# Incoming-edge counts in a two-layer graph attention kernel: 11 tiles a turn in 89 turns instead of 8 in 125, with the tiles' rows and columns made once in front of the first turn

**Profiler page.** The page is one execution under the profiler, slowest core; times in us unless marked ns, Lnnn a source line. Parts: engine busy times, 40 slices in busy tenths (PEclk is TensorE's granted clock), DMA queues, the critical chain, the costliest instruction groups (busy, mean ns, idle before and its releaser), DMA issues.

```text
span 7231.1 us, 129429 instructions
## 1 busy us (share of the span) xinstructions
PE 4827.4 (67%) x28090; PEld 3649.9 (50%) x28090; DVE 4588.6 (63%) x13753; ACT 3649.9 (50%) x9870; POOL 5036.3 (70%) x5319
## 2 busy tenths in 40 slices
PE   4677777777777777777777665665666665656655
PEld 3455555555555555555555434444444544445442
DVE  4677777777777777777777543565565565555645
ACT  2444444444444444444444444665666556556544
POOL 1777777777777777777777417777777777777750
PEclk8555555555555555555555555575575675665765
DMA  4222222222222222222222232222222222232223
GB/s 121 52 57 56 54 56 56 56 55 55 56 56 56 54 56 56 56 54 56 56 56 55 47 84 61 50 63 63 53 61 62 59 59 59 63 70 49 62 43 103
DMA packets 371096, 433.11 MB, mean 60 GB/s; under 512 B 202648, under 2 KB 269098, under 8 KB 369523
## 3 DMA queue, kind: packets, MB, share of 16 engines
q0 software_dynamic: 169600, 268.99, 18.7%
q1 hardware_dynamic: 197705, 153.87, 7.8%
q10 hardware_dynamic: 3250, 4.80, 0.2%
HBM read 350.77 MB, written 77.53 MB: 59 GB/s over the span
## 4 chain that ended last, share of the span: by engine, by line
POOL 69%; issue 23%; PE 4%; DMA 2%; SPq 1%; DVE 1%; POOLq 0%; ACT 0%; DVEq 0%; ACTq 0%
POOL big L684 69%; PE bank L1252 1%; PE bank L1020 1%; DMA y_d<-room 1%; DMA room<-y_d 0%; PE bank L1085 0%; DMA out_dram<-room 0%; PE bank L1253 0%; SPq L416 0%; PE bank L1249 0%; PE bank L1264 0%; SPq L427 0%; DMA t_int<-dst_pad 0%; DMA table<-zeros 0%; DMA room<-in_x_dram 0%
## 5 line engine op out<-in xcount | busy, mean ns | idle before, releaser
L684 POOL DMA_INDIRECT big<-table,c_idx x5300 | 5020.8, 947 | 1974.0 <-issue 1614.8
L773 ACT ACTIVATE side<-bank 64x512 bf16<-64x512 f32 (+1 forms) x1484 | 798.7, 538 | 2080.3 <-PE bank L1050 1995.2
L1085 PE MATMUL bank<-room,big 128*98 128x64 f32 x10600 | 1824.8, 352 | 5.5 <-ACT big L761 5.0
L1085 PEld LDWEIGHTS bank<-room,big 128*98 128x98 f32 x10600 | 1740.2, 266 | 18.9 <-ACT big L761 5.1
L761 ACT ACTIVATE big<-big,c_w 128x97 f32<-128x97 f32 x5300 | 1515.2, 366 | 0.1
L1050 PE MATMUL bank<-ident,room 128*64 128x128 f32 x5300 | 1350.8, 400 | 129.9 <-ACT side L773 77.4
L1112 PE MATMUL bank<-arena 128*125 128x250 bf16 x2000 | 658.8, 433 | 482.4 <-DVE arena L1443 348.7
L1050 PEld LDWEIGHTS bank<-ident,room 128*64 128x64 f32 x5300 | 774.9, 164 | 329.3 <-issue 168.2
L1171 PE MATMUL bank<-ident,c_v 128*25 128x128 f32 x212 | 86.9, 410 | 1180.6 <-DVE c_v L1550 1180.6
L1443 DVE TENSOR_TENSOR arena<-bank,arena 125x500 f32 x1000 | 678.7, 679 | 212.6 <-DVE arena L1443 75.7
L1171 PEld LDWEIGHTS bank<-ident,c_v 128*25 128x25 f32 x212 | 24.9, 117 | 1200.6 <-DVE c_v L1550 1150.4
(11 more groups left out here) (248 smaller groups left out, 6047.0 us busy)
## 6 DMA issues: line engine op xcount, KB each, us to landing
big<-table,c_idx POOLq DMA_INDIRECT x5300
counts_d<-arena SPq DMA_DIRECT2D x125, 390.6 KB
big<-table SPq DMA_DIRECT2D x125, 193.4 KB
a_win<-table SPq DMA_DIRECT2D x1060, 0.5 KB
arena<-counts_d SPq DMA_DIRECT2D x5, 3125.0 KB
room<-y_d SPq DMA_DIRECT2D x75, 187.5 KB, 2.4
t_int<-dst_pad SPq DMA_DIRECT2D x636, 12.5 KB
table<-room SPq DMA_DIRECT2D x50, 193.4 KB
```

What stands on the lines that cost most here:

```text
L684: pool.indirect_dma_start(rows[:, r, t, :], None, table, bass.IndirectOffsetOnAxis(ap=c_idx[:, r, t:t + 1], axis=0)).then_inc(ring["gather ...
L773: act.activation(onehot_t[0:W, k % TURN_BUFS, 0:n * P], psX[0:W, 0:n * P], ACT.Copy).then_inc(s["onehot_copied"], 1)
L1085: last = pe.matmul(bank_sum[PAIR[r]][0:SUMS, k * W:(k + 1) * W], rows[:, r, t, 0:SUMS], onehot[:, r, t, :], start=(t % GT == 0), stop=(t % ...
```

**Timings so far.**

| | value |
|---|---|
| median of 3 runs | 7233.9 us (7233.77 to 7237.39) |
| the profiled execution's own time | 7233.11 us |
| its span in the profile | 7231.1 us |
| GpSimd busy | 5036.3 us (70%) |
| TensorE busy, weight loads | 4827.4 us (67%), 3649.9 us (50%) |
| VectorE busy | 4588.6 us (63%) |
| ScalarE busy | 3649.9 us (50%) |
| share of the chain that ended last | GpSimd 69%, issue 23%, TensorE 4% |

**Computes.**

```python
def _gat_conv(x, src, dst, W, a_src, a_dst, b, n_nodes):
    h = x @ W.T
    alpha_s = h @ a_src
    alpha_d = h @ a_dst
    e = _leaky(alpha_s[src] + alpha_d[dst], NEG_SLOPE_ATT)
    m = jax.ops.segment_max(e, dst, num_segments=n_nodes)
    ex = jnp.exp(e - m[dst])
    z = jax.ops.segment_sum(ex, dst, num_segments=n_nodes)
    alpha = ex / z[dst]
    msg = h[src] * alpha[:, None]
    return jax.ops.segment_sum(msg, dst, num_segments=n_nodes) + b
...
h = jnp.maximum(_layernorm(x, axis=-1), 0.0)
# self loops are added to src and dst
h = _gat_conv(h, src, dst, W1, att_src1, att_dst1, b1, N)
h = _leaky(_graph_norm(h, gn_weight, gn_bias, gn_mean_scale), NEG_SLOPE_ACT)
h = _gat_conv(h, src, dst, W2, att_src2, att_dst2, b2, N)
h = _graph_norm(h, gn_weight, gn_bias, gn_mean_scale)
return x + _leaky(h + residual, NEG_SLOPE_ACT)
```

**Modification.** Layer 0 builds the counts from 11 tiles a turn in its first 89 turns (89 x 11 = 979 tiles, before 125 x 8 = 1000), and the last 36 turns build none. Each bin buffer spans 40 targets instead of 32. The indices of 1000 tiles are loaded in two DMAs, worked on by VectorE 1024 elements a partition at a time, transposed by TensorE (16 transposes) and copied by ScalarE to bf16 columns, once, behind the first indices and in front of the first turn; `load_build`, `rows_build`, `cols_build` and `turn_build` are gone from the turns. The offsets at which a tile's counts are added come from one row computed once. The turns 88 to 124 of layer 0 are written out instead of 120 to 124. The diff, cut to its core:

```diff
-BT = 8
+BT = 11
+NB = 89
+HALF = 6
+COL_TILES = 1000
+COL_GROUPS = 8
...
-SW = 32
-AT_STARTS, AT_CARRY, AT_FLUSH = 8, 13, 14
+SW = 40
+AT_PLACES = 5
+OFF_TILE = 255.0
+SLOTS = [1, 1, 1, 2, 2, 1, 2, 1]
...
-    BUILT = NCH * BE
-    NT = NCH * BT
+    BUILT = NB * BE
+    NT = NB * BT
...
+        def over_first(eng, turn, chain=None, per_round=0):
+
+            rounds = NB // RING
+            for r in range(RING):
+                turn(0, r)
+            with eng.Fori(1, rounds) as i:
+                if chain:
+                    chain.enter(i - 1, per_round)
+                for r in range(RING):
+                    turn(i, r)
+            if chain:
+                chain.leave(rounds - 1)
+            for c in range(rounds * RING, NCH):
+                turn(c // RING, c % RING)
...
+                def load_columns():
+
+                    for k, ap in enumerate((src, dst)):
+                        sp.dma_start(bulk_i[k][0:BLOCK, :].rearrange("p (g e) -> p g e", g=COL_GROUPS),
+                                     ap[0:COL_TILES * P].rearrange("(g p e) -> p g e", p=BLOCK, e=P)).then_inc(s["cols_in"], 16)
...
-                    for c in range(2):
-                        load_build(0, c)
+                    load_columns()
...
-                    over(sp, NCH, turn)
-                    flush((NCH - 1) // RING, (NCH - 1) % RING)
-                    sp.wait_ge(s["flushed"], 16 * NCH)
+                    over_first(sp, turn)
+                    sp.wait_ge(s["flushed"], 16 * NB)
...
-                        if l == 0 and k == LATE + 1:
+                        if l == 0 and k == LATE:
                             carry(i, r)
...
-                    over(act, count, turn, own, 3 * RING)
-                    look((count - 1) // RING, (count - 1) % RING)
+                    for k, (bank, at) in enumerate(col_banks):
+                        act.wait_ge(s["cols_turned"], k + 1)
+                        n = COL_TILES // 2
+                        act.activation(tile_cols[:, k // 2, at:at + n], bank[:, 0:n], ACT.Copy).then_inc(s["cols_made"], 1)
+                    over_first(act, turn, own, 3 * RING)
...
+                def turn_columns():
+
+                    pe.wait_ge(s["cols_ready"], 1)
+                    for k, (bank, _) in enumerate(col_banks):
+                        half = COL_GROUPS // 2
+                        for g_ in range(half):
+                            at = (k % 2 * half + g_) * P
+                            last = pe.transpose(bank[:, g_ * BLOCK:(g_ + 1) * BLOCK], bulk[3 - k // 2 * 2][0:BLOCK, at:at + P], ident[0:BLOCK, 0:BLOCK])
+                        last.then_inc(s["cols_turned"], 1)
...
                 def build(i, r, slot):
 
                     i, r = step(i, r, -1) if slot < LATE else (i, r)
-                    if not exists(NCH, i, r):
+                    if not exists(NB, i, r):
                         return
                     t, c = (slot - LATE) % BT, i * RING + r
-                    h = t // (BT // 2)
+                    h = t // HALF
                     pe.wait_ge(s["oh_made"], 4 * c + 2 * (h + 1))
                     since(pe, "binned", BT * c + t - 1)
                     passed()
                     for n in range(2):
-                        last = pe.matmul(bank_build[t % 2][0:BLOCK, n * CODE:(n + 1) * CODE], oh_lo[:, h, t % (BT // 2), n * BLOCK:(n + 1) * BLOCK],
-                                         oh_code[:, h, t % (BT // 2), :], start=True, stop=True)
+                        last = pe.matmul(bank_build[(BT * r + t) % 2][0:BLOCK, n * CODE:(n + 1) * CODE], oh_lo[:, h, t % HALF, n * BLOCK:(n + 1) * BLOCK],
+                                         oh_code[:, h, t % HALF, :], start=True, stop=True)
                     last.then_inc(s["built"], 1)
 
...
                         if l == 0:
-                            build(i, r, k)
+                            for slot in range(sum(SLOTS[:k]), sum(SLOTS[:k + 1])):
+                                build(i, r, slot)
...
-                        if l == 0 and k == BT - 1:
-                            turn_build(*after)
...
                 if l == 0:
-                    turn_build(0, 0)
+                    turn_columns()
                 if l == 0:
-                    over(pe, count, turn)
+                    over_first(pe, turn)
                 else:
                     over_tail(pe, turn)
-                if l == 0:
-                    for slot in range(LATE):
-                        build(count // RING, count % RING, slot)
...
+                def make_columns():
+
+                    a, b, c, d = (t[0:BLOCK, :] for t in bulk)
+                    by_tile = [t.rearrange("p (g e) -> p g e", g=COL_GROUPS) for t in (b, c)]
+                    dve.wait_ge(s["cols_in"], 32)
+                    bld.start(dve.tensor_copy(a, bulk_i[0][0:BLOCK, :]))
+                    bld.link(dve.tensor_copy(b, bulk_i[1][0:BLOCK, :]))
+                    bld.link(dve.tensor_scalar(d, a, 1.0 / KN, 0.5 / KN - 0.5, ALU.mult, ALU.add))
+                    bld.link(dve.tensor_scalar(c, d, ROUND, None, ALU.add))
+                    bld.link(dve.tensor_scalar(d, c, ROUND, None, ALU.subtract))
+                    bld.link(dve.scalar_tensor_tensor(out=a, in0=d, scalar=-float(KN), in1=a, op0=ALU.mult, op1=ALU.add))
+                    bld.link(dve.tensor_scalar(c, a, HI - 0.5, None, ALU.is_ge))
+                    bld.start(dve.scalar_tensor_tensor(out=d, in0=c, scalar=float(BLOCK), in1=d, op0=ALU.mult, op1=ALU.add))
+                    bld.link(dve.scalar_tensor_tensor(out=a, in0=c, scalar=-float(HI), in1=a, op0=ALU.mult, op1=ALU.add))
+                    bld.link(dve.tensor_tensor(by_tile[1], by_tile[0],
+                                               by_tile[0][:, :, 0:1].to_broadcast([BLOCK, COL_GROUPS, P]), ALU.subtract))
+                    bld.link(dve.scalar_tensor_tensor(out=a, in0=c, scalar=float(HI), in1=a, op0=ALU.mult, op1=ALU.add))
+                    bld.link(dve.tensor_scalar(c, b, head_end[0:BLOCK, :], OFF_TILE, ALU.is_ge, ALU.mult))
+                    bld.start(dve.tensor_reduce(masked[0:BLOCK, 2:3], c, AX, ALU.add))
+                    bld.link(dve.tensor_tensor(b, a, c, ALU.max))
+                    dve.sem_inc(s["cols_ready"], 1)
+
+                def make_places():
+
+                    n = NB - 1
+                    own_places = t_first[0:1, 0:NT].rearrange("p (c t) -> p c t", t=BT)
+                    bld.start(dve.memset(bases[0:1, 0:1], 0))
+                    bld.start(dve.memset(carries[0:1, 0:1], 0))
+                    bld.link(dve.tensor_copy(bases[0:1, 1:NB], t_last[0:1, BT - 1:NT - 1:BT]))
+                    bld.start(dve.tensor_tensor(carries[0:1, 1:NB], bases[0:1, 1:NB], bases[0:1, 0:n], ALU.subtract))
+                    bld.link(dve.tensor_tensor(own_places, own_places, bases[0:1, 0:NB].unsqueeze(2).to_broadcast([1, NB, BT]), ALU.subtract))
...
+                    n = HALF if h == 0 else BT - HALF
+                    shape = [P, n, CODE]
+                    if isinstance(c, int) and c == 0:
+                        dve.wait_ge(s["cols_made"], 4)
+                    since(dve, "built", BT * (c - 1) + h * HALF + n)
+                    at = bass.ds(c * BT + h * HALF, n)
                     wide = iota_code.unsqueeze(1).to_broadcast(shape)
-                    dve.tensor_tensor(oh_lo[:, h, :, :], wide, b_col[:, 5, tiles].unsqueeze(2).to_broadcast(shape), ALU.is_equal).then_inc(s["oh_made"], 1)
-                    dve.tensor_tensor(oh_code[:, h, :, :], wide, b_col[:, 7, tiles].unsqueeze(2).to_broadcast(shape), ALU.is_equal).then_inc(s["oh_made"], 1)
-
...
+                    dve.tensor_tensor(oh_lo[:, h, 0:n, :], wide, tile_cols[:, 0, at].unsqueeze(2).to_broadcast(shape), ALU.is_equal).then_inc(s["oh_made"], 1)
+                    dve.tensor_tensor(oh_code[:, h, 0:n, :], wide, tile_cols[:, 1, at].unsqueeze(2).to_broadcast(shape), ALU.is_equal).then_inc(s["oh_made"], 1)
...
+                def next_places(i, r):
 
                     c = base + i * RING + r
-                    link(dve.tensor_copy(offs[0:1, (r + 1) % RING, AT_STARTS:AT_STARTS + GROUPS], first_i[0:1, bass.ds(c * GROUPS, GROUPS)]))
+                    link(dve.tensor_copy(offs[0:1, (r + 1) % RING, 0:GROUPS], first_i[0:1, bass.ds(c * GROUPS, GROUPS)]))
+                    if l == 0 and exists(NB, i, r):
+                        c = i * RING + r
+                        n = BT if exists(NB, *step(i, r, 1)) else LATE
+                        link(dve.tensor_copy(offs[0:1, (r + 1) % RING, AT_PLACES:AT_PLACES + n], t_first[0:1, bass.ds((c + 1) * BT - LATE, n)]))
...
-                    new = bank_build[t % 2][0:BLOCK, 0:2 * CODE].rearrange("p (n j h) -> p j n h", n=2, h=HI)
+                    new = bank_build[(BT * r + t) % 2][0:BLOCK, 0:2 * CODE].rearrange("p (n j h) -> p j n h", n=2, h=HI)
                     dve.tensor_tensor(place, new, place, ALU.add).then_inc(s["binned"], 1)
...
```

(120 more changed lines are left out.)

24 lines of the change are left out of this document (8 added, 16 removed).

**Outcome.** The edit cost 3.2% of the run time.

| | before | after |
|---|---|---|
| median of 4 runs | 7235.65 us | 7465.44 us (7463.43 to 7468.88) |
| ratio after / before | | 1.0319, 95% interval 1.0304 to 1.0334 |
| the profiled execution's own time | 7233.11 us | 7468.88 us |
| its span in the profile | 7231.1 us | 7466.8 us |

A forecast was written before the change was run, and what follows sets the result against it. The prediction took GpSimd's gathers, 31.3 us a turn, to bound both edge passes, with about +1 us of VectorE work hidden. Only layer 0's shorter end counted: 7233.9 - 15.8 = 7218 us, between 7206 and 7231.

The forecast's parts named there:

- GpSimd's gathers set both passes at 31.3 us a turn: Both edge passes: 25 gathers take 31.3 us, the turn; only the ends or a turn beyond 31.3 us move the time.
- GpSimd's lead: Layer 0's 89 turns with 11 tiles: gathers run some 28 us ahead, taken off the 62 us of the slower case.
- Three more tiles cost VectorE 3.8 us and the dropped operations give back 2.8 us: VectorE's turn in layer 0: additions 2.0 us, one-hot work 1.8 us, against about eighteen small operations, estimated at 2.8 us.
- Net about +1 us, less than the wait, so the first 89 turns keep the gather's pace: Layer 0's turns: VectorE's wait of 2.9 us for gathered rows covers the added work; the 36 lighter turns gain nothing.
- The slower way that was named: Layer 0's 89 turns: VectorE and TensorE alternate tile by tile, 32.0 us a turn, about 7252 us; slower overall had chance 0.08.
- The work in front of turn 0 delays no gather: Start of layer 0: bulk work runs during the gathers of turns 0 and 1 (62 us) and delays none.
- The end of layer 0 becomes 15.8 us shorter: Last gather to last sums in layer 0: 39.8 us becomes like layer 1's 24.05 us, 15.8 us less.

**Why the prediction was wrong.**

The main cause: besides adding three tiles, the change moved builds in TensorE's in-order stream ahead of window sums (the tiles 4 to 7 of a turn, counted from 0, a step or two earlier). Builds so moved wait for additions that VectorE makes late in its turn, the window sums behind them wait too, and VectorE stands 4.92 us a turn for the last sum, where it stood 1.66 us before. The turn grew from 31.3 to 34.55 us. With the builds and VectorE's additions back in the old order and all 11 tiles kept, the kernel took 7244.9 us in place of 7465.4 us: 220.5 us are the order. It is TensorE's half of it: from that old order, three builds moved a step or two ahead, in front of earlier sums, brought 7535.3 us, and VectorE's third addition moved ahead of the window additions brought 7225.6 us. (In both, one more build moved by a step, behind the last sum.)

Point by point:

- GpSimd's gathers set both passes at 31.3 us a turn, and only a longer turn or the ends can move the time: right. The loss is all in GpSimd's waits for indices that a longer turn (34.55 us) makes late. Of 89 x 3.24 = 288 us, 251.5 us show there (276.6 us in 82 waits, less 25.1 us of issue that they replaced). That the other 36 us are GpSimd's lead is argued: its first wait for indices inside layer 0 comes only after 300 us. The prediction had put the lead at 28 us and named no row for it.
- Three more tiles cost VectorE 3.8 us and the dropped operations give back 2.8 us, net about +1 us a turn: right as a sum of busy time. VectorE was busy 22.4 us a turn before, 19.6 us with the small operations gone, and 23.2 us with 11 tiles, 3.6 us of them for the three tiles, net +0.8 us.
- "Net about +1 us, less than the wait, so the first 89 turns keep the gather's pace": this is the step that failed. It set busy time against VectorE's wait for gathered rows (2.9 us) and took its other waits as fixed. The wait in front of the window additions went from 1.66 to 4.92 us a turn, and a new one of 0.63 us (36.7 / 58) came at the segment maxima (L1574), where VectorE, free of the column work, now waits for TensorE: part of the 2.8 us given back was never on the path. Even in the old order the step fails, by less: there the wait for rows is used up, a turn takes 31.7 us, and 11 tiles cost 35.0 us against eight (7244.9 against 7209.9 us). The diff showed the cause, two builds in each of the steps 3 and 4 of TensorE's turn, and the prediction didn't follow that stream.
- The slower way that was named, VectorE and TensorE waiting for each other tile by tile, with 32.0 us a turn and 7252 us: the right pair of engines, with a turn 2.55 us too short and a chance far too low. It counted the waits among additions; those grew only from 1.71 to 2.40 us a turn. The waiting was at the sums.
- The work in front of turn 0 delays no gather: right in that none waited for it, wrong by 2.7 us in that six gathers beside it took 1.03 to 1.68 us and not 0.94 us. With eight tiles a turn and the columns made once, the kernel took 7209.9 us, 23.5 us less than before.
- The end of layer 0 becomes 15.8 us shorter: right, 16.3 us (39.8 to 23.55 us in the changed kernel).

The Trainium skill, "PSUM — Partial Sum Buffer", section "Engine vs sequencer instructions", says that the queues of ScalarE, VectorE and GpSimd are strict FIFOs and that matmuls start and complete in program order. By that rule a sum can't pass a build that waits, and the trace agrees: TensorE stood idle 1.28 us in front of the build at 1556.91 us and did the window sum behind it only at 1558.24 us.

What 11 tiles cost by themselves is small: in the old order a turn is 31.7 us, 0.4 us over the gathers. The start of the turn, 1.35 us in the mean, is part of it; that before it lay inside the wait for gathered rows is argued.

**What to carry to other kernels.**

Where two engines hand work back and forth, a budget of busy time against one wait doesn't tell whether more work fits: follow each in-order stream through one turn, and ask of every instruction that is moved ahead what it waits for and who waits for the work behind it. Side work that waits for the other engine belongs behind the results that this engine is waiting for; side work of the waiting engine belongs in front of its wait, as with the third addition. And a wait that costs nothing while another engine sets the pace (4.82 us a turn with eight tiles) becomes the turn when the room is used up.

**What the runs showed of the hardware.**

- When no wait is left, VectorE's start of a turn takes 0.58 to 0.60 us from its last addition to the reduction, but 3.6 to 4.0 us in every fourth turn, all of it "issue". In the changed kernel it is 3.64 us in front of the reduction at 1021.04 us, 3.61 us at 1159.06 us, 3.87 us at 1297.36 us, and 0.58 or 0.59 us in the turns between. The loop's body has four turns, so the long one comes once a round; in the old order with 11 tiles the mean of 62 turns is 1.35 us. With eight tiles in the new order 16 of 64 turns show it (61.0 us), and the others wait for rows instead. That the loads of 16 offsets are in it is only argued.
- VectorE works on 125 x 1024 float32 in 0.69 to 0.75 us as a cast or a `tensor_scalar` of one tensor, and in 1.22 or 1.23 us with two tensors or as a reduction. The 14 bulk operations took 13.6 us (185.53 to 199.10 us), where VectorE had stood 11.4 us waiting for the first gathers; turn 0 began at 200.5 us and not at 197.6 us, and no gather waited for it. Six gathers ran longer beside it, though: 1.31, 1.03, 1.15, 1.69 and 1.65 us from 185.04 to 193.09 us and 1.53 us at 198.38 us, where before all took 0.94 to 0.97 us. Why they were longer, no run shows.
- The lighter 36 turns left TensorE's granted clock where it was: 0.50, its 1.2 GHz, from 3300 to 4400 us, with TensorE 60% busy, and 0.63 on the average from 5000 to 7000 us, in layer 1, with 64% busy.
